# A graph network kernel: source lists held by partition, the aggregation passes written out, and two buffers for each hand-over in the dense attention stages

## The chip, the cores and the metric

One core of a Trainium2 chip runs the whole program. The metric is device time in microseconds (us) of one execution. The kernel before has a median of 13049.58 us over 3 runs.

## The reference

A graph of N = 6250 nodes with D = 64 features and E = 206250 edges, sorted by destination, goes through eight message-passing layers:

```python
# SAGE, three layers (ea = edge_attr @ emb)
msg = relu(x[src] + ea); agg = segment_sum(msg, dst) / count(dst)
x = relu(agg @ Wl + bl + x @ Wr)          # no relu in the third
# GIN, two layers
agg = segment_sum(edge_weight[:, None] * x[src], dst)
x = relu(agg @ W1.T) @ W2.T               # then rows normalised
# attention, three layers, 8 heads of 8
e = leaky_relu(alpha_s[src] + alpha_d[dst])
alpha = exp(e - max_over_dst(e)) / sum_over_dst
x = segment_sum(alpha * h[src], dst) + b
```

Between them lie residual additions, layer norms and a product with summed wide edge attributes.

## The kernel before

**Groups and blocks.** Edges are cut into NG = 231 groups of 896 (7 columns of 128 partitions). A pass adds all groups into a table of destinations in SBUF (`accT`). In the first two kinds of layer most groups are taken four at a time as a block, through a sorted or dense form of the adjacency, and the rest are "plain" groups: their source rows are gathered from DRAM by seven indirect DMAs of GpSimd (POOL) each. `sage_pass` runs 46 blocks of 13 pieces in its first call (`first_pass`, which also builds the blocks: it scatters the edges into bins, turns them and stores the adjacency) and 38 blocks with two plain groups each in the two later calls. `gin_pass` runs 46 blocks. `gat_pass`, the attention, has no blocks: all 231 groups are gathered, seven indirect DMAs each.

**Loops.** `over_blocks(body, B)` writes out the first UB = 6 blocks with Python integers, then runs a hardware loop (`Fori`) whose body holds 6 blocks, so that block numbers in it are registers, and then writes out the B % 6 that are left. Every engine has its own such loop. `gat_pass` is already written out in full (`steps`). `wait()` issues its semaphore waits and, where there was one, an increment of `s_passed` behind them.

```python
            def rest(fori):
                with fori(1, B // UB) as it:
                    for u in range(UB):
                        body(it * UB + u, u, it)
                for b in range(UB * (B // UB), B):
                    body(b, b % UB, b // UB)
```

**Source lists.** The indices of a plain group are a DMA of SyncE (SP) into `idx[s]` (L824, L1383), asked when the slot is free; POOL waits for it (`s_idx`). In `gat_pass` two groups are asked at once into a ring in `wgt` (`ask`, L2055), eight groups ahead. In `sage_pass` SP asks in a later call for 6 pieces of the stored adjacency (L853) first, and then for indices (L824) and attributes (L828).

**Order in a block.** `add_block` (L1119, L1457) adds a block's sum to `accT` and marks its end. In a later SAGE pass the vector engine (DVE) takes `plain_add` (L1128) in its order between the pieces: what it waits for holds up the pieces behind it.

**Dense stages.** Each handles NCH = 13 chunks of 512 nodes. `gat_dense(k, nxt)`: TensorE forms denominators into `bank[0]` (L1952), DVE takes the reciprocal (L1920) and multiplies (L1925) into `abuf`, ScalarE (ACT) adds the bias into `xbuf` (L1979); then, with `nxt`, TensorE makes scores and rows (L1769, L1529), ACT copies two score rows (L1776, L1777), DVE copies the values (L1786), sets 8 rows to one (L1787) and copies the table tile (L1788), which SP stores. In the last stage (`nxt` is None) DVE adds the residual (L1913) and does a layer norm (L1543 to L1551), whose square root is taken by ACT (L1555), and SP stores `out`. `gin_dense1` ends the GIN layers and does the same attention hand-over. Each buffer (`bank[0]`, `bank[1]`, `bank[4]`, `bank[7]`, `abuf`, `xbuf`, `tbuf`, `gbuf`) exists once. The chunks of `gat_dense` are hardware loops with the first one or two written out; those of `gin_dense1` are written out, but for SP's.

## Time and profile before

| | us |
|---|---|
| median of 3 runs | 13049.58 (13047.55 to 13057.02) |
| profiled execution, its own time | 13058.03 |
| its span, first to last instruction | 13056.2 |

| engine | busy us | share of the span |
|---|---|---|
| TensorE matmul (PE) | 9646.8 | 74% |
| TensorE weight load (PEld) | 8506.7 | 65% |
| GpSimd (POOL) | 8084.3 | 62% |
| VectorE (DVE) | 7856.8 | 60% |
| ScalarE (ACT) | 4419.9 | 34% |

No engine is near full over the whole span: the stages have different limits, and the shares are means over them. The granted TensorE clock is 0.679 of full speed in the mean; a granted 0.50 is 1.2 GHz, 1.00 is 2.4 GHz, and what lies between is a mix of the two.

### The profile page before, as it was taken

The numbers are of one execution on the slowest core, as the hardware profiler recorded it, in microseconds if no ns is written. First come the engines' busy times: TensorE is split into PE (matmuls) and PEld (weight loads), VectorE is DVE, ScalarE is ACT, GpSimd is POOL, SyncE is SP. The second block draws the span as 40 slices with busy tenths as digits, with TensorE's granted clock in tenths as the row PEclk, the third lists the DMA queues.
The fourth block names the chain that finished last, engine by engine and source line by source line (L and its number), as shares of the span: only waits on it lengthen the run. The fifth ranks groups of instructions, "written<-read, shape, count | busy, mean of one in ns | idle before, by whom it ended". The sixth has DMA issues, their size and how long they took to land. (4 is left out here: it accounts for less than half of the span.)

```text
span 13056.2 us, 279441 instructions
## 1 busy us (share of the span) xinstructions
PE 9646.8 (74%) x80887; PEld 8506.7 (65%) x80888; DVE 7856.8 (60%) x22966; ACT 4419.9 (34%) x9661; POOL 8084.3 (62%) x8266
## 2 busy tenths in 40 slices
PE   5888888887998997888666666666666666666665
PEld 4777777776887886888455555545555554555553
DVE  6766666666666662111466666666666666666666
ACT  2444444444333320000133333333333333333333
POOL 5555555553666664444177777747777765777773
PEclk9877777777999998989655555555555555555555
DMA  4555555554665666767243444424444433344442
GB/s 137 173 167 168 165 168 167 167 163 114 189 189 161 184 171 217 251 213 250 68 96 96 96 96 96 96 60 96 96 96 96 96 77 79 96 96 96 96 96 50
DMA packets 1402713, 1723.20 MB, mean 132 GB/s; under 512 B 392505, under 2 KB 1132980, under 8 KB 1400987
## 3 DMA queue, kind: packets, MB, share of 16 engines
q1 hardware_dynamic: 753754, 705.87, 18.5%
q10 hardware_dynamic: 384064, 707.19, 17.0%
q0 software_dynamic: 263424, 292.78, 12.5%
q8 instruction: 648, 10.62, 0.3%
q14 instruction: 823, 6.73, 0.2%
HBM read 1347.67 MB, written 357.22 MB: 131 GB/s over the span
## 5 line engine op out<-in xcount | busy, mean ns | idle before, releaser
L2085 POOL DMA_INDIRECT rows<-gat_table,wgt x2457 | 2344.0, 954 | 1309.7 <-issue 747.9
L2085 POOL DMA_INDIRECT Y<-gat_table,wgt x2394 | 2283.0, 954 | 729.6 <-issue 729.6
L912 POOL DMA_INDIRECT bins<-scratch,slots x1288 | 1283.0, 996 | 1211.2 <-DVE slots L1178 489.0
L979 PE MATMUL bank<-xT 112*64 112x120 f32 (+1 forms) x12688 | 1513.1, 282 | 0.0
L924 POOL DMA_INDIRECT rows<-node_table,idx x1106 | 1128.7, 1020 | 536.2 <-issue 331.9
L979 PEld LDWEIGHTS bank<-xT 112*64 112x64 f32 (+1 forms) x12688 | 1445.9, 148 | 12.1
L2098 PE MATMUL scores<-ident,rep 128*128 128x128 f32 x2436 | 611.0, 429 | 1107.5 <-ACT rep L2181 1107.5
L2098 PE MATMUL scores<-ident,scratch 128*128 128x128 f32 x2415 | 605.6, 428 | 1032.3 <-ACT scratch L2181 1032.3
L1268 ACT ACTIVATE xT<-xT 112x256 f32<-112x256 f32 x1586 | 657.6, 415 | 2063.5 <-DVE xT L1106 1582.4
L2139 PE MATMUL bank<-sel,msg 128*72 128x32 f32 x9702 | 1308.6, 309 | 0.0
L2139 PEld LDWEIGHTS bank<-sel,msg 128*72 128x72 f32 x9702 | 1215.6, 237 | 44.5
L2098 PEld LDWEIGHTS scores<-ident,rep 128*128 128x128 f32 x2436 | 471.9, 223 | 1163.8 <-ACT rep L2181 1163.8
L2098 PEld LDWEIGHTS scores<-ident,scratch 128*128 128x128 f32 x2415 | 467.6, 222 | 1088.2 <-ACT scratch L2181 1088.2
L1101 DVE TENSOR_TENSOR xT<-counts,xT 112x480 f32<-112x480 f32 x1586 | 1031.8, 651 | 184.1 <-PE bank L979 142.8
L2234 DVE CUSTOM_DVE_ANT_0 work<-scores,work 128x896 f32<-128x896 f32 x1041 | 1102.1, 1083 | 24.0 <-PE scores L2098 22.6
L969 PE MATMUL bank<-xT,work 112*128 112x120 f32 x4784 | 860.5, 337 | 313.9 <-ACT work L1274 264.5
L1106 DVE TENSOR_TENSOR xT<-scores,xT 112x256 f32<-112x256 f32 x1256 | 527.5, 420 | 915.8 <-PE scores L960 823.9
L969 PEld LDWEIGHTS bank<-xT,work 112*128 112x128 f32 x4784 | 759.0, 239 | 475.5 <-issue 462.4
L1394 POOL DMA_INDIRECT rows<-node_table,idx x658 | 623.9, 948 | 695.8 <-DVE msg L1443 250.9
L1254 ACT ACTIVATE work<-work,xT 112x128 f32<-112x128 f32 x2392 | 758.1, 388 | 28.7 <-DVE work L1111 26.2
L2125 PE MATMUL bank<-scratch,work 128*128 128x64 f32 x2772 | 739.7, 421 | 0.0
L2173 ACT ACTIVATE work<-work,subcol 128x896 f32<-128x896 int32 x696 | 681.7, 1026 | 32.0 <-DMA work<-in_dst_rows 31.6
(260 smaller groups left out, 19398.8 us busy)
## 6 DMA issues: line engine op xcount, KB each, us to landing
work<-in_dst_rows SPq DMA_DIRECT2D x693, 448.0 KB
xT<-bins ACTq DMA_DIRECT2D x1586, 119.0 KB
adj<-work ACTq DMA_DIRECT2D x598, 240.0 KB
work<-adj ACTq DMA_DIRECT2D x184, 780.0 KB
xT<-adj ACTq DMA_DIRECT2D x184, 780.0 KB
work<-near_table SPq DMA_DIRECT2D x988, 128.0 KB
near_table<-work SPq DMA_DIRECT2D x598, 128.0 KB
bins<-zeros ACTq DMA_DIRECT2D x46, 1547.0 KB
```

Of the source, the lines that this page charges most:

```text
L912: nc.gpsimd.indirect_dma_start(bins, bass.IndirectOffsetOnAxis(slots[u % 2][:, r * G + j:r * G + j + 1], 0), binf[r][:, j, :], None).then_ ...
L924: nc.gpsimd.indirect_dma_start(rows[s][:, k, 0:D], None, table, bass.IndirectOffsetOnAxis(idx[s][:, k:k + 1], 0)).then_inc(s_rows[s].handl ...
L969: last = nc.tensor.matmul(adj_sum[:, c * MW:(c + 1) * MW], turned[k % R][0:SL, c * P:(c + 1) * P], far_hot[k % RR][0:SL, c * MW:(c + 1) * ...
L979: last = nc.tensor.matmul(sums[u % SR][0:width, 0:MW], cellf[k % RR][0:SL, c, 0:width], far_hot[k % RR][0:SL, c * MW:(c + 1) * MW], start= ...
L1101: nc.vector.tensor_tensor(far_hot[s][0:SL, :].rearrange("p (c m) -> p c m", m=MW), bc(counts[0:SL, 1:MW + 1], [SL, PC, MW], 1), bc(payf[s] ...
L1254: last = nc.scalar.activation(w, w, ACT.Copy, scale=payf[s][0:SL, c, D + 2:D + 3])
L2085: nc.gpsimd.indirect_dma_start(rows[s][:, j, :], None, gat_table, bass.IndirectOffsetOnAxis(edge_sources[:, s * G + j:s * G + j + 1], 0)). ...
L2098: last = nc.tensor.transpose(score_banks[s % 2][:, j * P:(j + 1) * P], reps[s % 2][:, j, :], ident[:])
L2125: last = nc.tensor.matmul(edge[:, h * QUAD * 2 * H:(h * QUAD + n) * 2 * H], choice[s % RR][0:n * WIN, h * P:(h + 1) * P], avm4[0:n * WIN, ...
L2139: last = nc.tensor.matmul(wide[s % 2][0:ROW, 0:WIN], msg[s % R][:, j, :], sel[s % R][:, j, :], start=j == 0, stop=j == G - 1)
L2173: nc.scalar.activation(fars[s % 2][k], bufA[s % R][:].bitcast(I32), ACT.Square, bias=columns_of[s % 2][:, k:k + 1], scale=BIG).then_inc(q[ ...
L2234: nc.vector.tensor_tensor_reduce(out=fars[s % 2][k], in0=score_banks[s % 2][:, 0:GE], in1=fars[s % 2][k], scale=1.0, scalar=-3.0e38, op0=A ...
```

## The change

1. Source indices are laid out by partition once more (`src_cols`). The plain groups' lists are loaded once in the prologue (`listed`); before the attention, all lists are loaded over `wgt` during `gin_dense1`. The index DMAs of the passes, and POOL's waits for them, go.
2. `over_blocks` and POOL's loops are written out in full; `wait()` no longer increments `s_passed` where all counts are integers.
3. The chunk loops of the dense attention stages are written out and `bank[0]`, `bank[1]`, `bank[4]`, `bank[7]`, `abuf`, `xbuf`, `tbuf` and `gbuf` get a second buffer each; ACT activates one chunk ahead. Eight rows of ones in `accT` are set by POOL instead of DVE. DVE gets a wait for its own product (`mean_ready`) behind it.

```diff
             def rest(fori):
-                with fori(1, B // UB) as it:
-                    for u in range(UB):
-                        body(it * UB + u, u, it)
-                for b in range(UB * (B // UB), B):
+                for b in range(UB, B):
                     body(b, b % UB, b // UB)
...
-            if some:
+            if any(not isinstance(c, int) for s, c in some):
                 engine.sem_inc(s_passed.handle, 1)
...
-                        wait(po, (s_idx[s], 16 * lap + 16), (q["rows_free"], n - RR + 1))
+                        wait(po, (q["rows_free"], n - RR + 1))
                         for k in range(G):
                             nc.gpsimd.indirect_dma_start(rows[s][:, k, 0:D], None, table,
-                                                         bass.IndirectOffsetOnAxis(idx[s][:, k:k + 1], 0)
+                                                         bass.IndirectOffsetOnAxis(listed_of(n + g0, k), 0)
...
-            if due(16 * c):
-                ve.wait_ge(s_tab.handle, s_tab.at(16 * c))
-            ve.sem_inc(s_passed.handle, 1)
-            nc.vector.tensor_copy(chunk(accT, LO, c), flat(bank[4][LO, :]))
-            nc.vector.tensor_scalar(chunk(accT, slice(D, ROW), c), flat(zeros[D:ROW, :]), 1.0, None, ALU.add)
-            nc.vector.tensor_copy(gbuf[:], by_tile(bank[7], ROW)).then_inc(q["gtile_ready"].handle, 1)
+            if due(c - 1):
+                ve.wait_ge(s_gtab[c % 2].handle, s_gtab[c % 2].at(16 * (c // 2)))
+            nc.vector.tensor_copy(chunk(accT, LO, c), flat(score_of[c % 2][LO, :]))
+            nc.vector.tensor_copy(gbufs[c % 2], by_tile(row_of[c % 2], ROW)).then_inc(q["gtile_ready"].handle, 1)
...
                 @block.sync
                 def _(sp):
+                    sp.dma_start(edge_sources, A["src_cols"]).then_inc(s_sources.handle, 16)
                     attend_sp(sp)
...
-                        nc.vector.tensor_tensor(flat(abuf[LO, :]), flat(inverse), chunk(accT, LO, c), ALU.mult
+                        nc.vector.tensor_tensor(flat(means[c % 2]), flat(inverse), chunk(accT, LO, c), ALU.mult
                                                 ).then_inc(q["mean_ready"].handle, 1)
+                        ve.wait_ge(q["mean_ready"].handle, q["mean_ready"].at(c + 1))
                     mean(0)
-                    body(1)
-                    with ve.Fori(2, NCH) as c:
-                        body(c)
+                    for c in range(NCH):
+                        if c + 1 < NCH:
+                            mean(c + 1)
+                        attend_ve(ve, c) if nxt else finish(c)
...
-                    body(0)
-                    with ac.Fori(1, NCH) as c:
-                        body(c)
-                        if not nxt:
-                            root(ac, c)
+                    activate(0)
+                    for c in range(NCH):
+                        if c + 1 < NCH:
+                            activate(c + 1)
+                        if nxt:
+                            attend_act(ac, c)
+                        else:
+                            root(ac, c + 1)
...
+                if nxt:
+                    @block.gpsimd
+                    def _(po):
+                        for c in range(NCH):
+                            po.wait_ge(q["prod_ready"].handle, q["prod_ready"].at(c + 1))
+                            nc.gpsimd.memset(chunk(accT, slice(D, ROW), c), 1.0).then_inc(q["cleared"].handle, 1)
...
-                        po.wait_ge(s_idx[s // 2].handle, s_idx[s // 2].at(it * 16 + 16))
                         if due(g - GR + 1):
                             po.wait_ge(q["msg_ready"].handle, q["msg_ready"].at(g - GR + 1))
```

## Rows read from the trace of the kernel before

**Rows 1.** Windows: first SAGE pass, first attention pass, last dense stage.

```profile
core 0: us, PE busy (x) PEld busy (x) DVE busy (x) ACT busy (x) POOL busy (x), PEclk, DMA share, GB/s
69.30:3092.40 3023.10, 2412.48 (x23537) 2161.86 (x23537) 2045.70 (x3829) 1364.10 (x4004) 1664.96 (x1617) 0.80 0.56 165
...
6491.40:8565.30 2073.90, 1361.07 (x7623) 1208.76 (x7623) 1321.37 (x5086) 770.32 (x1387) 1542.36 (x1617) 0.50 0.40 94
...
12922.70:13056.20 133.50, 39.20 (x78) 10.24 (x78) 95.80 (x131) 42.84 (x50) 0.00 (x0) 0.50 0.05 12
```

**Rows 2.** Windows: first SAGE pass, 2 blocks, 2 blocks, 36 blocks.

```profile
277.30:399.30 122.00, 98.39 (x1024) 87.93 (x1024) 88.66 (x168) 59.14 (x174) 73.38 (x70) 0.85 0.60 177
399.30:525.30 126.00, 105.55 (x1024) 95.19 (x1023) 88.96 (x167) 59.15 (x174) 72.52 (x70) 0.78 0.59 172
525.30:2863.50 2338.20, 1894.67 (x18398) 1701.33 (x18398) 1598.25 (x2989) 1064.93 (x3132) 1300.25 (x1260) 0.79 0.56 167
```

**Rows 3.** Windows: second SAGE pass, 5, 32, 2 blocks; third, 4, 32 blocks.

```profile
3234.40:3334.70 100.30, 100.26 (x1464) 89.28 (x1463) 71.34 (x166) 32.45 (x76) 76.82 (x73) 1.00 0.72 196
3334.70:4002.30 667.60, 650.75 (x9296) 576.93 (x9294) 458.19 (x1048) 206.43 (x477) 451.40 (x445) 0.98 0.68 186
...
3562.30:3608.50 46.20, 43.54 (x590) 38.40 (x588) 29.19 (x66) 13.05 (x32) 28.37 (x28) 0.93 0.65 177
4121.10:4201.80 80.70, 80.66 (x1176) 71.88 (x1175) 57.08 (x134) 26.42 (x62) 59.56 (x59) 1.00 0.72 196
4201.80:4885.80 684.00, 657.88 (x9296) 583.29 (x9295) 459.57 (x1049) 205.81 (x477) 456.20 (x445) 0.97 0.66 181
```

**Rows 4.** Windows: first GIN pass, 3 blocks and 8 blocks.

```profile
5018.60:5058.10 39.50, 34.90 (x354) 34.65 (x354) 3.90 (x13) 0.00 (x0) 29.75 (x33) 1.00 0.84 275
5182.80:5290.80 108.00, 93.06 (x944) 92.41 (x944) 11.01 (x32) 0.00 (x0) 52.90 (x56) 1.00 0.78 254
```

**Rows 5.** Timeline: start of the third SAGE pass (start, us, what, [idle before]).

```profile
4069.98 1.83 PE L993 MATMUL scores<-emb,work 112*128 112x448 f32 x2 [1.65 <-DMA work<-in_attr]
4070.35 0.96 POOL L924 DMA_INDIRECT rows<-node_table,idx  x1 [13.19 <-DMA idx<-in_src]
...
4080.69 0.62 DVE L1128 TENSOR_TENSOR msg<-rows,scores 128x448 f32<-128x448 f32 x1 [10.82 <-DMA rows<-node_table,idx]
```

**Rows 6.** POOL in the first attention pass: its waits, its first gather.

```profile
POOL rows L2085 <- issue: 249.3, 818, 0.3
```

```profile
6493.59 0.94 POOL L2085 DMA_INDIRECT rows<-gat_table,wgt  x1 [273.93 <-DMA wgt<-in_src]
```

**Rows 7.** Attention dense stages: two timeline rows, one grouped row (one form).

```profile
8575.18 3.35 DVE L1920 RECIPROCAL scratch<-scores 64x512 f32<-64x512 f32 x1 [1.24 <-PE scores L1952]
8578.70 1.21 DVE L1925 TENSOR_TENSOR scratch<-scratch,accT 64x512 f32<-64x512 f32 x1 [0.18 <-DVE scratch L1920]
```

```profile
L1787 DVE TENSOR_SCALAR accT<-zeros 8x512 f32 x22 | 15.2, 692 | 0.3
```

**Rows 8.** Timeline: `gin_dense1` (first row), last dense stage.

```profile
6416.23 0.18 DVE L1550 RECIPROCAL st<-st 128x4 f32<-128x4 f32 x1 [0.27 <-ACT st L1555]
...
12941.90 3.35 DVE L1920 RECIPROCAL scratch<-scores 64x512 f32<-64x512 f32 x1 [0.31 <-DVE scratch L1551]
...
12994.02 1.22 DVE L1925 TENSOR_TENSOR scratch<-scratch,accT 64x512 f32<-64x512 f32 x1 [0.33 <-DVE scratch L1920]
...
12997.37 1.28 ACT L1555 ACT_TABLE_LOAD   x1
...
12998.90 0.18 DVE L1550 RECIPROCAL st<-st 128x4 f32<-128x4 f32 x1 [1.30 <-ACT st L1555]
...
13000.03 3.35 DVE L1920 RECIPROCAL scratch<-scores 64x512 f32<-64x512 f32 x1 [0.49 <-DVE scratch L1551]
...
13050.35 0.42 DVE L1913 TENSOR_TENSOR scratch<-scores,X 128x256 f32<-128x256 f32 x1 [2.39 <-DMA out<-scratch]
```

**Rows 9.** The page's DMA queues that fetch instructions (packets, MB, share).

```profile
q8 instruction: 648, 10.62, 0.3%
q14 instruction: 823, 6.73, 0.2%
```

More of the change, by code:

```diff
@@ L181, in build @@
         zeros = sb("zeros", [P, CH])
-        idx = [sb(f"idx{i}", [P, G], I32) for i in range(RR)]
+        idx = sb("idx", [P, G], I32)
+        listed = sb("listed", [P, LISTED * G], I32)
         rows = [sb(f"rows{i}", [P, G, ROW]) for i in range(RR)]
@@ L279, in build @@
         s_tab = sem("table_written")
+        s_gtab = [sem(f"attention_rows_stored{i}") for i in range(2)]
         s_out = sem("output_written")
         s_passed = sem("waits_passed")
-        s_idx = [sem(f"idx_loaded{i}") for i in range(RR)]
+        s_sources = sem("sources_listed")
         s_bA = [sem(f"bufA_loaded_or_row_kept{i}") for i in range(R)]
@@ L936, in _ @@
                             scatter(b, b)
-                    over_blocks(body, B)(po.Fori)
+                    for b in range(B):
+                        body(b, b % UB, b // UB)
                     for k in range(spares):
@@ L1479, in gin_pass @@
             sum_further(name, table, False, False)
-        def chunks(fori, body, link=None, peeled=1):
-            for c in range(peeled):
-                if link is not None:
-                    link.offset = c * link.per
-                body(c)
-                if link is not None:
-                    link.per = link.close()
-            with fori(peeled, NCH) as c:
-                if link is not None:
-                    link.offset = c * link.per
-                body(c)
-            if link is not None:
-                assert link.close() == link.per
-                link.sem.total = link.per * NCH
-        def a_chunk_behind(fori, lead, follow):
-            lead(0)
-            lead(1)
-            follow(0)
-            with fori(2, NCH) as c:
-                lead(c)
-                follow(c - 1)
-            follow(NCH - 1)
         LO = slice(0, D)
@@ L1965, in _ @@
                     denominators(0)
                     denominators(1)
-                    forward(0)
-                    with pe.Fori(2, NCH) as c:
-                        denominators(c)
-                        forward(c - 1)
-                    forward(NCH - 1)
+                    for c in range(NCH):
+                        if c + 2 < NCH:
+                            denominators(c + 2)
+                        forward(c)
                 @block.scalar
                 def _(ac):
-                    def body(c):
+                    through = "scored" if nxt else "nodes_ready"
@@ L1989, in _ @@
-                    if not nxt:
-                        root(ac, NCH)
+                        else:
+                            root(ac, c + 1)
+                if nxt:
+                    @block.gpsimd
+                    def _(po):
+                        for c in range(NCH):
+                            po.wait_ge(q["prod_ready"].handle, q["prod_ready"].at(c + 1))
+                            nc.gpsimd.memset(chunk(accT, slice(D, ROW), c), 1.0).then_inc(q["cleared"].handle, 1)
                 @block.sync
@@ L2067, in body @@
                                          ).then_inc(s_bA[s % R].handle, 16)
-                        if s % 2 == 0 and not (isinstance(g, int) and g + AHEAD >= ASKED):
-                            ask(*to(g, s, it, AHEAD))
-                    for g in range(0, AHEAD, 2):
-                        ask(g, g, 0)
                     steps(body, 0, NG)(sp.Fori)
-                    for k in range(RR):
-                        sp.wait_ge(s_idx[k].handle, s_idx[k].at(16 * slot_total(k, RR, ASKED // 2)))
                 @block.gpsimd
@@ L2319, in gat_pass @@
             s_ve.done(s_ve.total)
-            for s in range(RR):
-                s_idx[s].done(16 * slot_total(s, RR, ASKED // 2))
             for s in range(GR):
```

176 lines of the change are left out of this document (74 added, 102 removed).

## The prediction

> **What bounds the kernel now.** I read the timeline for the times of `add_block` (a block's end) and of the stages' first and last instructions, cut windows there, and then read in each stage which wait ends last. The chain that ended last covers only the last dense stage, so it prices that stage alone.
>
> The first SAGE pass takes 3023 us, the largest stage [rows 1]. Its period per block is the thing to see: 2338.2 / 36 = 64.95 us in the hardware loop, but 126.0 / 2 = 63.0 for the last two blocks written out ahead of it, and 122.0 / 2 = 61.0 for the two before those [rows 2]. The matmul count per block is the same. PE is busy 81% in the loop, DVE 68%: neither is full, and the block is a chain between them. The granted clock tells the first two apart from the rest (0.85 against 0.78 and 0.79, each a mix of 2.4 and 1.2 GHz); PE's busy time was lower there, 49.2 a block against 52.8 and 52.6.
>
> The later SAGE passes are full of matmuls while written out: 100.26 of 100.3 busy, 20.06 us a block; 20.18 in the third pass. Over the 32 blocks behind them the mean is 20.86 and 21.38 [rows 3]. The excess sits where the loops jump back: the two blocks around the second such place take 46.2 where two others take 40.1, and the clock dips there (0.93). GIN has 13.17 us a block written out and 13.50 in the loop [rows 4].
>
> An attention pass (2074 us) is POOL's: 1542 busy in 1617 gathers [rows 1], and its waits are 0.3 each, for nothing that the profile shows [rows 6]; 954 ns of gather and 0.3 of gap make 1.25, and 1617 of them 2021. No wait for an index list stops it but the first. Its PE, at 1.2 GHz all through, has slack. Dense attention chunks are DVE's chain; in the last stage ACT's two table loads a chunk stand in it [rows 8].
>
> **The change part by part.** All is measured in the profiled execution, own time 13058.0 (span 13056.2, 1.8 around it), which is 8.4 above the median of the runs.
>
> *First SAGE pass written out.* 36 blocks leave the loop. At the loop's clock the written-out block is 63.0, so 36 x 1.95 = 70.2 gained. At the clock of the very first blocks it would be 36 x 3.95 = 142; if the clock gives everything back, 0. I take 63.0, since 0.78 and 0.79 are the same mix, and the early blocks followed a stretch with little PE work.
>
> *Later SAGE passes.* 667.6 - 32 x 20.06 = 25.7 and 684.0 - 32 x 20.18 = 38.3: 64.0. Nothing is below these floors, as PE is busy without a gap there. By the Trainium skill, Runtime: NRT & Kernel Launch, section Instruction fetch mechanics, instructions are prefetched in order and a taken branch to a page not held stalls the engine until it is fetched; the trace agrees in these passes, some 6 us for a jump of all engines. By that rule alone the first SAGE pass and GIN, whose excess is spread over all blocks, would gain only at their jumps, and the sum would be 94 less.
>
> *GIN.* 35 looped blocks in each pass, (13.50 - 13.17) x 70 = 23.1. The gap is DVE's and PE's register work between the sums of one block and the next; POOL's index waits lie beside it.
>
> *Index lists in the SAGE passes.* At the start of the third pass POOL's first gather waits 13.2 us for its list, queued on SP behind the pieces; DVE stands in `plain_add` until the rows are there, 10.8 us, and the pieces behind it with it [rows 5]. The list in SBUF lets the gather start with the pass; then the attribute product is last (4069.98 + 1.83 = 4071.8), 8.9 earlier than 4080.7. PE had some work meanwhile, so I take 7 for each of the two later passes, 14, between 0 and 17.8. In steady state these lists are off the path (PE is full).
>
> *Attention passes.* The waits go, but POOL keeps its 1.25 a gather; only the 2.2 us from the stage's start (6491.4) to the first gather (6493.59) go: 2 x 3 = 6. SP's fewer issues free nothing that is late.
>
> *Rows of ones to POOL.* 692 ns off DVE per chunk [rows 7]. `gin_dense1` is bound by DVE: 13 x 0.69 = 9.0. POOL is idle there, and its memset has no row; it runs beside DVE unless they contend. As bounds: it costs nothing, or it holds DVE as long as DVE's own did, and then 27 us over the three stages are not gained. I take nothing, the next stage's gather being far behind it.
>
> *Two buffers in the two `gat_dense` stages with a next layer.* DVE is nearly full, so buffers add little: 13 x 0.69 = 9.0, and the second reciprocal, 1.24 behind the denominators [rows 7], comes 1.1 earlier. The gap from reciprocal to product shrinks from 0.33 (looped) to 0.18 (written out), which the new wait behind the product eats (0.17 taken, from like waits of DVE on itself). 10.1 a stage, 20.2. The new wait stands ahead of the copies of the chunk before, which nothing but DVE delays.
>
> *Last stage.* A chunk is 9.69: (13000.03 - 12941.90) / 6 [rows 8]. ACT loads a table ahead of each function, 1.28, so DVE waits 1.30 for the root where `gin_dense1`, written out and alternating copies with roots, has no load and waits 0.27 [rows 8]. Written out, I expect the same here: -1.03. The gaps 0.49 and 0.33 become 0.31 and 0.18 [rows 7, 8]: -0.33; the new wait +0.17. So -1.19 x 12 = 14.3, less 1.28 for the one load that stays, plus 2.39 for the last chunk's wait on the store of the one before, plus 1.1 at the start: 16.5. By the Trainium skill, ScalarE: Activation LUTs, section Table sets: the hidden batching unit, cheap functions such as identity and copy lie in every set, beside each expensive one; by it the loads would go too.
>
> *Prologue.* One more load issue, under 1 us, taken as nothing.
>
> Sum: 70.2 + 64.0 + 23.1 + 14 + 6 + 9.0 + 20.2 + 16.5 = 223.0. 13058.0 - 223.0 = 12835; less the 8.4, **12826** against the median.
>
> **The rivals.**
>
> *The clock takes the first pass back.* A denser PE gets more of 1.2 GHz and the block stays at 64.95. For it: the clock was 0.85 at the start and fell as work filled up. Against: two written-out blocks at 0.78 took 63.0. 12826 + 70 = 12896.
>
> *The first pass does better.* Blocks of 61.0, from a clock of 0.85 again or from the dropped increments behind waits (the written-out blocks of before still had them): 12826 - 72 = 12754.
>
> *The table loads stay*, one pair a chunk: 12 x 1.03 - 1.28 = 11 lost, 12837. Against: `gin_dense1`.
>
> *Contention of POOL's memsets with DVE*: up to 27 lost, 12853. By the Trainium skill, SBUF — State Buffer, section SBUF: two separate sides, the two share one port pair, an exclusive lock for a whole instruction; gathers that stretch beyond their usual 0.95 in the attention passes are of that kind, and no run here shows a memset.
>
> *Slower: the code is fetched too late.* Straight code is longer in DRAM. 1471 instruction packets, 17.35 MB [rows 9], for 279441 instructions are 62 bytes each: the loops' code is already fetched anew each time round, so the traffic stays. If each packet stalled an engine on the path by 223 / 1471 = 0.15 us, all would be lost; at 0.2 it would be 12826 + 294 = 13120. Against: the written-out blocks and the attention passes fetch the same way and show no such gaps.
>
> **How the numbers follow.** As forecast, 12790 to 12865 (with the loads or the memsets going wrong inside it): 0.62. Clock rival, 12865 to 12920: 0.16. Better first pass, 12730 to 12790: 0.16. Slower: 0.03. The rest, some other loss up to no change: 0.03. The range reaches to both neighbours' centres, 12750 to 12905. A measurement of this kernel tells 0.2% (26 us) from no change: faster 0.96, same 0.01, slower 0.03.
>
> **What the profile after would show.** Windows of the first pass at 63 us a block with a clock of 0.77 to 0.79; 20.1 to 20.2 in the later ones with no PE gap every sixth block; 13.2 in GIN; first gathers within 0.3 us of each pass's start; gathers still 1.25 apart, passes of 2072; no copy of a ones row on DVE in `gat_dense`, its chunks 0.8 shorter; two or so table loads in the last stage, its chunks at 8.5. The prediction is wrong if the first pass's blocks are not at 63, which is the largest and least certain term, or if the attention passes change length.

## The result, and the profile after

The changed kernel took 12557.73 us, median of 8 runs (12554.97 to 12568.50), beside 13056.55 us of 8 runs of the kernel before: a ratio of 0.9619, with a 95% interval from 0.9609 to 0.9630. That is 499 us saved where 223 were forecast, and 268 us below the predicted 12826, outside the range of 12750 to 12905. The profiled execution has a span of 12560.1 us, 496.1 less than before. Cut into stages by the same instructions in both traces (ends of blocks, first and last gathers), the 496 us lie here:

| stretch | before | after | gained | forecast |
|---|---|---|---|---|
| first SAGE pass, from the start of the program (69 us ahead of the pass) to its last block | 3086.4 | 2827.6 | 258.8 | 70.2 |
| second and third SAGE pass, first to last block | 768.0 + 782.6 | 733.5 + 733.5 | 83.6 | 64.0 |
| from a pass's last block to the next one's first, SAGE 2, SAGE 3, GIN 1, GIN 2 | 451.6 | 425.3 | 26.3 | 14 |
| the two GIN passes, first to last block | 601.6 + 602.3 | 578.8 + 575.1 | 50.0 | 23.1 |
| GIN's last block to the first attention gather (`gin_dense1`) | 201.1 | 185.6 | 15.5 | 9.0 + 2 |
| three attention passes, first to last gather | 6101.7 | 6098.7 | 3.0 | 0 |
| between them (two `gat_dense`) | 146.4 + 143.4 | 126.8 + 126.4 | 36.6 | 20.2 + 4 |
| last gather to the end | 171.3 | 148.7 | 22.6 | 16.5 |

No stage lost. Every forecast but that of the gathers was too small, and the first pass holds 189 of the 273 us that were missing. These are the windows of the changed kernel that answer to [rows 2] to [rows 4]: two blocks, two blocks and 36 blocks of the first pass; then the second and the third SAGE pass, the second GIN pass and the first attention pass, whole.

```profile
core 0: us, PE busy (x) PEld busy (x) DVE busy (x) ACT busy (x) POOL busy (x), PEclk, DMA share, GB/s
270.40:387.20 116.80, 92.36 (x1024) 82.70 (x1024) 88.53 (x168) 59.01 (x174) 71.76 (x70) 0.91 0.63 185
387.20:505.90 118.70, 100.69 (x1024) 90.10 (x1024) 88.44 (x168) 59.29 (x175) 71.96 (x70) 0.83 0.62 182
505.90:2622.10 2116.20, 1740.32 (x18397) 1563.50 (x18397) 1591.34 (x2989) 1065.31 (x3133) 1296.93 (x1260) 0.87 0.62 184
...
2968.65:3702.12 733.47, 733.46 (x10759) 658.27 (x10757) 523.18 (x1215) 238.14 (x553) 574.99 (x521) 1.00 0.71 195
3788.46:4521.97 733.51, 733.50 (x10759) 658.30 (x10757) 523.10 (x1214) 238.12 (x553) 575.11 (x520) 1.00 0.71 194
5298.70:5873.80 575.10, 513.18 (x5213) 509.51 (x5213) 57.88 (x181) 0.00 (x0) 292.76 (x305) 1.00 0.78 255
6059.40:8092.30 2032.90, 1332.33 (x7444) 1182.19 (x7445) 1300.70 (x4998) 763.32 (x1368) 1540.41 (x1617) 0.50 0.40 95
```

A block of the first pass takes 2116.2 / 36 = 58.8 us, not 63.0, with the same DVE work (1591 us against 1598 in [rows 2]) and a granted clock of 0.87 where it was 0.79. Look at the first two rows: these blocks were written out in the kernel before too, and they took 61.0 and 63.0 there. Writing out cannot have shortened them; something else in the change did. The later SAGE passes take 733.5 / 37 = 19.82 a block, below what I had called their floor of 20.06. PE is busy all through them, but POOL is at its limit there too: it waits for nothing but its 0.3 us "issue" before each gather, up to the last one, which in SAGE 2 ends 10 us after the last block's sum. In the attention pass the gathers are as they were: POOL's waits are again 0.3 us each "for issue".

```profile
POOL rows L2030 <- issue: 249.0, 817, 0.3
```

And POOL's only waits in the second SAGE pass of the changed kernel (2951 to 3712 us):

```profile
POOL rows L925 <- issue: 165.2, 542, 0.3
```

The first gathers come at once, as forecast: one row at the start of the third SAGE pass, where 13.19 us of waiting stood in [rows 5], and one at the start of the first attention pass; the second row's 177 us lie ahead of the stage.

```profile
3752.48 0.96 POOL L925 DMA_INDIRECT rows<-node_table,listed  x1 [0.96 <-POOLq L1541]
...
6059.42 0.95 POOL L2030 DMA_INDIRECT rows<-gat_table,wgt  x1 [177.25 <-POOLq L1761]
```

The dense attention stages answer to [rows 7, 8]. First two reciprocals of a `gat_dense` stage, then a chunk of the last stage.

```profile
8157.31 3.33 DVE L1887 RECIPROCAL scratch<-scores 64x512 f32<-64x512 f32 x1
8157.79 1.15 POOL L1952 MEMSET accT<- 8x512 f32 x1 [4.72 <-PE scores L1908]
8160.67 1.21 DVE L1891 TENSOR_TENSOR scratch<-scratch,accT 64x512 f32<-64x512 f32 x1
8161.92 1.22 DVE L1746 COPY accT<-bank 64x512 f32<-64x512 f32 x1
8162.96 0.46 DVE L1747 COPY work<-bank 128x288 f32<-128x288 f32 x1
8163.35 3.33 DVE L1887 RECIPROCAL scratch<-scores 64x512 f32<-64x512 f32 x1
...
12481.47 0.18 DVE L1512 RECIPROCAL st<-st 128x4 f32<-128x4 f32 x1 [0.27 <-ACT st L1517]
12482.14 3.35 DVE L1887 RECIPROCAL scratch<-scores 64x512 f32<-64x512 f32 x1
...
12490.17 3.35 DVE L1887 RECIPROCAL scratch<-scores 64x512 f32<-64x512 f32 x1
```

A chunk of `gat_dense` is 6.04 us (8157.31 to 8163.35) and one of the last stage 8.03 (forecast: 8.5). From the end of the reciprocal (8157.31 + 3.33 = 8160.64) to the product it feeds there are now 0.03 us; in [rows 7, 8] the same gap was 0.18 and 0.33, and I had reckoned with 0.18 for a written-out stage. This small gap is where the search for the missing 273 us starts.

### The profile page after: what moved, and what is told of

It is laid out like the page before. It is cut to its first block and busy times, and to the rows that moved or that the text cites. A ratio compares the mean times of both kernels' runs of the same rounds, so it can differ in the third digit from the quotient of the medians.

```text
span 12560.1 us, 243468 instructions
## 1 busy us (share of the span) xinstructions
PE 9400.8 (75%) x80887; PEld 8300.6 (66%) x80888; DVE 7797.1 (62%) x22927; ACT 4395.8 (35%) x9638; POOL 8210.0 (65%) x8293
## 5 line engine op out<-in xcount | busy, mean ns | idle before, releaser
L913 POOL DMA_INDIRECT bins<-scratch,slots x1288 | 1314.1, 1020 | 965.7 <-issue 676.0
L981 PE MATMUL bank<-xT 112*64 112x120 f32 (+1 forms) x12688 | 1474.0, 278 | 0.0
L925 POOL DMA_INDIRECT rows<-node_table,listed x1106 | 1216.9, 1100 | 338.7 <-issue 337.8
L981 PEld LDWEIGHTS bank<-xT 112*64 112x64 f32 (+1 forms) x12688 | 1403.6, 145 | 11.7
L1103 DVE TENSOR_TENSOR xT<-counts,xT 112x480 f32<-112x480 f32 x1586 | 1028.2, 648 | 105.7 <-issue 91.4
L1383 POOL DMA_INDIRECT rows<-node_table,listed x658 | 632.4, 961 | 641.4 <-DVE msg L1432 256.4
L971 PE MATMUL bank<-xT,work 112*128 112x120 f32 x4784 | 781.6, 314 | 243.4 <-ACT work L1274 242.8
L971 PEld LDWEIGHTS bank<-xT,work 112*128 112x128 f32 x4784 | 682.9, 219 | 396.8 <-ACT work L1254 364.5
```

The source lines that it names most:

```text
L913: nc.gpsimd.indirect_dma_start(bins, bass.IndirectOffsetOnAxis(slots[u % 2][:, r * G + j:r * G + j + 1], 0), binf[r][:, j, :], None).then_ ...
L925: nc.gpsimd.indirect_dma_start(rows[s][:, k, 0:D], None, table, bass.IndirectOffsetOnAxis(listed_of(n + g0, k), 0)).then_inc(s_rows[s].han ...
L971: last = nc.tensor.matmul(adj_sum[:, c * MW:(c + 1) * MW], turned[k % R][0:SL, c * P:(c + 1) * P], far_hot[k % RR][0:SL, c * MW:(c + 1) * ...
L981: last = nc.tensor.matmul(sums[u % SR][0:width, 0:MW], cellf[k % RR][0:SL, c, 0:width], far_hot[k % RR][0:SL, c * MW:(c + 1) * MW], start= ...
L1103: nc.vector.tensor_tensor(far_hot[s][0:SL, :].rearrange("p (c m) -> p c m", m=MW), bc(counts[0:SL, 1:MW + 1], [SL, PC, MW], 1), bc(payf[s] ...
```

## What the small gap is

A gap of the same kind shows between engines. Two instructions of a piece in the first SAGE pass, before: DVE joins, ACT takes over.

```profile
1207.17 0.42 DVE L1106 TENSOR_TENSOR xT<-scores,xT 112x256 f32<-112x256 f32 x1 [3.61 <-PE scores L960]
...
1207.72 0.42 ACT L1268 ACTIVATE xT<-xT 112x256 f32<-112x256 f32 x1 [2.34 <-DVE xT L1106]
```

And after:

```profile
1205.38 0.42 DVE L1108 TENSOR_TENSOR xT<-scores,xT 112x256 f32<-112x256 f32 x1
...
1205.84 0.42 ACT L1268 ACTIVATE xT<-xT 112x256 f32<-112x256 f32 x1 [8.63 <-DMA bins<-zeros]
```

Before, ACT starts 0.13 us behind DVE's end (1207.59 to 1207.72); after, 0.04 (1205.80 to 1205.84). In the source two things differ at this hand-over: before, this block lies in the hardware loop, so its wait is against a register, and `wait` adds an increment of `s_passed` behind it. The run `inc_all` below puts the increment back and leaves the counts integers, and its gap is 0.13 again (1259.328 to 1259.457), so the increment alone is enough. With the increment, the records show the wait as an instruction of its own ahead of the one that does the work; without it, the wait is part of the instruction that does the work. The trace's instruction records of this hand-over to ACT, with start in us, ns, operation and semaphores (before, below it after, and last `inc_all`):

```
1207.623   17 EVENT_SEMAPHORE  $S[180]>= $S[107]++
1207.721  417 ACTIVATE         $S[181]++

1205.840  417 ACTIVATE         $S[177]>= $S[178]++

1259.360   17 EVENT_SEMAPHORE  $S[177]>= $S[109]++
1259.457  417 ACTIVATE         $S[178]++
```

$S[107], in `inc_all` $S[109], is the counter of passed waits. In my prediction this stood only as half a sentence in a rival. So the theory to test was:

- **Hand-over theory:** most of what I missed is this increment, some 0.1 us at each hand-over, in the SAGE and GIN passes.
- **Lists theory:** the list loads that went had slowed every block.
- **Loop theory:** writing out is worth far more than 1.95 us a block.

## The experiments

All times of stages below are from one profiled execution each. The kernel before took 13021 us (median) on the chip of the first four runs and 13051 and 13052 on those of the others; the attention passes, 2025 against 2033 us each between first and last gather, make some 25 of these 30. Stages are therefore compared with each other, not totals across chips.

**All increments back, in the changed kernel** (`inc_all`).

```diff
-            if any(not isinstance(c, int) for s, c in some):
+            if some:
                 engine.sem_inc(s_passed.handle, 1)
...
                         ve.wait_ge(q["ids_split"].handle, q["ids_split"].at(b + 1))
+                        ve.sem_inc(s_passed.handle, 1)
...
                         ve.wait_ge(q["bins_hot"].handle, q["bins_hot"].at(b + 1))
+                        ve.sem_inc(s_passed.handle, 1)
```

> The changed kernel, with the increment put back behind every wait of the SAGE and GIN passes on all five engines (and behind the two waits of DVE on itself in the split of the sources); passes still written out, lists still in SBUF, dense stages as changed. Hand-over theory: what was mis-sized is this increment; with it a wait is an instruction of its own ahead of the one that waits, without it the wait on a constant is part of that instruction, some 0.1 us earlier at each hand-over, and PE's shorter gaps raise its granted clock. By it the first SAGE pass goes from 58.5 us a block back to 62 to 63, with a clock near 0.79 instead of 0.87, GIN from 13.01 to 13.15, the later SAGE passes from 19.84 to about 20.1, and the total to 12740 to 12780. Lists theory (the loads of lists took SP and DMA time from every block): the block stays at 58.5 and the total within 15 us of 12558.

Measured: 12713.24 us, ratio to before 0.9765 (0.9749 to 0.9782). The 36 blocks:

```profile
518.72:2740.67 2221.95, 1823.58 (x18397) 1641.03 (x18397) 1598.51 (x2990) 1065.02 (x3132) 1314.11 (x1260) 0.82 0.58 175
```

61.7 us a block and a clock of 0.82; the later SAGE passes 741.1 and 741.5, GIN 602.3 and 600.7. That is most of the way back, a little short of what the hand-over theory had asked for (62 to 63 a block, a clock near 0.79, a total of 12740 to 12780). The lists theory is out. The first pass up to its last block takes 130 us more than in the changed kernel (2957.7 to 2827.6), the four later passes 7.6, 8.0, 23.5 and 25.6. In the SAGE passes this isn't the whole account: the ways behind them, to the first block of the next pass, get shorter, 75.1 us where they were 86.3, and 106.3 where they were 114.6; so from first block to first block SAGE 2 takes 816.2 (819.8 without increments) and SAGE 3 847.8 (848.1). What the increments cost lies in the first pass and in GIN. The pages count 255415 instructions with the increments and 243468 without: 11947 more. The whole span is 12707.0 against 12560.1, 147 more; as this chip runs the three attention passes in 24 us less, the increments cost some 171.

By the Trainium skill, Perfetto Trace Analysis, section Identifying Dependency Chains, instructions that wait on several engines may have an EventSemaphore instruction with further conditions ahead of them; the trace agrees, as the changed kernel keeps such records on DVE (one with two conditions, 50 ns, at 1205.400).

**Loops back, in the changed kernel** (`looped`): `over_blocks` as before, POOL left written out.

> The changed kernel with the passes of all engines but POOL back in hardware loops of six blocks (so their waits inside the loops are against registers and have their increments again; the first six and the last two blocks have none). Lists in SBUF and dense stages as changed. Hand-over theory: blocks in the loop 64 to 65 us, blocks 0 to 5 of the first pass, which have no increments, 58.3 as in the changed kernel; the later SAGE passes dip every sixth block again, GIN 13.5; total 12820 to 12880. Loop theory (jumps and register work alone, my forecast): the same place, so this run sizes parts one and three of the change: before minus 13056 to this is what lists and dense stages gave, expected 80 to 110 us beyond any effect of POOL being written out. Lists theory: 60 us a block even in the loop, total below 12750.

Measured: 12867.31, ratio 0.9879 (0.9863 to 0.9896). Blocks 0 to 5, which are written out, and the 36 in the loop:

```profile
212.52:503.55 291.03, 234.10 (x2556) 209.31 (x2556) 221.00 (x416) 147.79 (x435) 182.38 (x177) 0.90 0.62 186
503.55:2852.94 2349.39, 1885.88 (x18399) 1695.13 (x18399) 1598.80 (x2990) 1065.96 (x3133) 1328.73 (x1260) 0.79 0.55 166
```

58.2 us a block in front of the loop (291.03 / 5), 65.3 in it, in the same kernel with the same lists. So it is neither the lists nor POOL's code; GIN is back at 600.2 and 595.9. The total is 154 us under the kernel before on the same chip, where I had put 80 to 110 on lists and dense stages: the dense attention stages gave 75, the ways from the last block of a pass to the first of the next 48, and the written-out blocks of the first pass, without increments now, 31.

**Writing out alone, in the kernel before** (`before_unrolled`): in `over_blocks` the loop becomes `for b in range(UB, B)`, and nothing else changes.

> The kernel before with nothing changed but the passes written out on all engines; increments behind waits, list loads and dense stages as before. My forecast's own step alone: 63.0 us a block in the first SAGE pass, 20.06 and 20.18 in the later ones, 13.15 in GIN; 157 us off, 12900. Hand-over theory: the same, since the increments stay. Loop theory (writing out gives the whole 6.4 us a block): 58.5 us a block, 12710.

Measured: 12841.97, ratio 0.9861 (0.9844 to 0.9877), 179 us where my forecast for this step had 157. (The stages of the two profiled executions, which lay 9 us under and 8 us over their medians, add up to 196.) By stages it was off both ways. The later SAGE passes gave 24.6 + 39.3 = 63.9, forecast 64.0. GIN gave nothing: 602.3 and 602.4, after 601.6 and 602.3. The first pass gave 132.8 up to its last block, 121.7 of it in the 36 blocks, forecast 70.2. The windows say why: three blocks of the first pass, one by one, and two of GIN.

```profile
519.71:582.80 63.09, 53.15 (x512) 47.85 (x512) 44.37 (x84) 29.58 (x87) 36.48 (x35) 0.77 0.57 173
582.80:642.90 60.10, 47.45 (x514) 42.69 (x512) 44.38 (x84) 29.58 (x87) 36.74 (x35) 0.90 0.59 178
642.90:703.90 61.00, 49.98 (x513) 44.75 (x512) 44.33 (x84) 29.47 (x87) 36.75 (x35) 0.84 0.59 178
...
4834.49:4847.64 13.15, 11.63 (x118) 11.55 (x118) 1.38 (x4) 0.00 (x0) 9.80 (x12) 1.00 0.83 270
4847.64:4862.45 14.81, 13.30 (x118) 13.21 (x118) 1.29 (x4) 0.00 (x0) 11.15 (x13) 0.88 0.74 244
```

Equal work takes 60 to 63 us, with a granted clock from 0.90 to 0.77. The kernel before had shown both kinds of block ahead of its loop, 61.0 and 63.0 [rows 2], and I took one for the rule and the other for a start-up effect; the 36 blocks are a mixture, 61.57. In GIN a written-out block with increments takes 13.15, but every third or fourth falls to a clock of 0.88 and takes 14.81 (13 of the 45 periods of the first pass). My [rows 4] were cut from stretches of 3 and 8 blocks in which no such block lay.

**The lists loaded by group again, in the changed kernel** (`lists_back`).

```diff
+                        wait(sp, (s_rows[s], 16 * G * lap))
+                        sp.dma_start(lists[s][:], A["src"][ds(n + g0, 1), :, :].rearrange("o p j -> (o p) j")
+                                     ).then_inc(s_idx[s].handle, 16)
...
-                        wait(po, (q["rows_free"], n - RR + 1))
+                        wait(po, (s_idx[s], 16 * lap + 16), (q["rows_free"], n - RR + 1))
```

> The changed kernel with the list loads by group put back in the SAGE and GIN passes: one load on SP and one wait on POOL for each group, and the sources of a binned block read in the old order. No increments behind waits, passes written out. Hand-over theory: 58.5 us a block and the clock at 0.87; only the starts of the later SAGE passes get later, 7 and 14 us, total 12575 to 12590. Lists theory: 60 to 63 us a block, total over 12640.

Measured: 12560.67, ratio 0.9641 (0.9625 to 0.9657). The 36 blocks take 2122.1 (58.9 a block), the later passes 734.4 and 732.4, GIN 578.7 and 575.0: steady state is untouched. (The total is under the expected 12575 to 12590 because this chip is the one with the shorter attention passes.) The way from one pass to the next grows by 7.2, 12.2 and 5.9 us ahead of SAGE 2, SAGE 3 and the first GIN pass. Where the increments are in, the same ways differ by more: from `before_unrolled` to `inc_all`, whose lists are in SBUF, by 9.7, 22.8 and 13.7.

**The increments on one engine each, in the changed kernel** (`inc_pe`, `inc_ve`, `inc_ac`), as in `inc_all` but in that engine's waits alone.

> The changed kernel, with the increments back behind PE's waits alone in the SAGE and GIN passes. With all engines' increments back, a block of the first pass took 61.7 us and a GIN block 13.15 with a clock dip every third or fourth; the question is which engine's hand-overs it was. If the 3.2 us a block are spread by how often an engine is released last: PE stood waiting 5.3 us a block for ACT and 4.4 for DVE in the changed kernel, so PE has about a third of the hand-overs, block 59.5 to 60. The later SAGE passes, where PE is full: their 0.2 us a block (19.84 to 20.05) is PE's own queue, so all of it comes back here. GIN: PE's queue too, 13.10 to 13.15.

> The changed kernel, with the increments back behind DVE's waits alone in the SAGE and GIN passes. By the hand-over theory DVE has the dearest one (138 ns from the event to the operation, against 98 on ACT, in the trace before), and it stands in each piece's chain twice: half of the 3.2 us a block or more, block 60 to 60.5. The later SAGE passes stay at 19.84, as DVE is off their path. GIN stays at 13.01 unless DVE's sum releases PE late.

> The changed kernel, with the increments back behind ACT's waits alone in the SAGE and GIN passes. ACT's hand-over is 98 ns and it issues two loads a piece behind such waits: a quarter to a third of the 3.2 us a block, block 59.3 to 60. SAGE passes two and three and GIN as in the changed kernel.

| | instructions more | span | 36 blocks | SAGE 2, SAGE 3 | GIN 1, GIN 2 |
|---|---|---|---|---|---|
| changed kernel | | 12560.1 | 2116.2 | 733.5, 733.5 | 578.8, 575.1 |
| PE | 1669 | 12565.2 | 2133.0 | 730.2, 730.1 | 575.0, 574.7 |
| DVE | 2613 | 12686.3 | 2178.0 | 744.0, 744.0 | 602.7, 602.8 |
| ACT | 5134 | 12639.5 | 2174.8 | 734.4, 733.5 | 577.1, 576.7 |
| all | 11947 | 12707.0 | 2221.9 | 741.1, 741.5 | 602.3, 600.7 |

DVE's cost most, 61.8 us in the 36 blocks, where the trace has 1764 more wait records on DVE; ACT's cost 58.6 with 2088 more, PE's 16.8 with 828 more. PE's are less than the third I expected, ACT's more (60.4 us a block, expected at most 60), DVE's as expected (60.5). The three add up to 137.2 where all together cost 105.7, so they are not shares of one sum. Each of the three is one run. One of my expectations was plainly wrong: the later SAGE passes and GIN lose nothing by PE's increments, which even gain 3.3 us a pass in SAGE. GIN loses by DVE's. The later SAGE passes get 10.5 us longer by DVE's from first to last block, but the ways behind them 10.3 and 9.6 shorter (76.0 and 105.0), so from first block to first block they take 820.0 and 849.0, as in the changed kernel (819.8 and 848.1). POOL shows why: these are its rows in SAGE 2, first the changed kernel's (2951 to 3712 us), then DVE's run (3028 to 3757).

```profile
L925 POOL DMA_INDIRECT rows<-node_table,listed x542 | 597.1, 1102 | 165.2 <-issue 165.2
```

```profile
L933 POOL DMA_INDIRECT rows<-node_table,listed x540 | 559.8, 1037 | 168.6 <-issue 163.1 <-DVE msg L1138 5.5
```

In the changed kernel a gather takes 1102 ns in the mean and the last one ends 10 us after the last block's sum; the last plain group's rows are waited for, and with them the end of the pass:

```profile
3702.12 0.27 DVE L1121 TENSOR_TENSOR accT<-accT,bank 64x120 f32 x1 [0.65 <-DVE accT L1140]
...
3715.57 0.62 DVE L1130 TENSOR_TENSOR msg<-rows,scores 128x448 f32<-128x448 f32 x1 [9.12 <-DMA rows<-node_table,listed]
```

In DVE's run a gather takes 1037 and the last ends 31 us ahead of the last block's sum. In GIN DVE has four such waits a block, and their increments decide between 13.01 and 13.20 us (13.15 with all engines' increments) and with it how often the clock falls, 12 of 45 blocks against 2:

```profile
3043.12:3787.13 744.01, 740.18 (x10761) 658.34 (x10758) 522.93 (x1215) 238.15 (x553) 548.15 (x529) 1.00 0.69 192
4712.17:5314.83 602.66, 533.33 (x5216) 529.66 (x5216) 58.58 (x180) 0.00 (x0) 289.66 (x306) 0.97 0.75 244
```

That is DVE's run, the second SAGE pass and the first GIN pass. PE's work in GIN is longer (533.3 us against 516.5) at a lower clock (0.97 against 0.99). Why the blocks themselves take 744.0 and not 733.5 in a pass in which PE is busy 99.5% these rows don't tell, since the ends of matmuls are modelled and a wait inside such a stretch is not seen.

**Work on PE that nothing uses, in the changed kernel's first pass** (`fill22`).

```diff
+            def fill(n):
+                if first_pass:
+                    for _ in range(n):
+                        nc.tensor.matmul(bank[6][96:P, 0:P], ident16[:, 96:P], ident16[:], start=True, stop=True)
...
+                        fill(2)
                         wait(pe, (q["weighed"], qn + 1), (q["far_hot_ready"], qn + 1), (q["adj_out_ready"], qn))
...
+                        fill(2)
                         wait(pe, (q["near_ready"], qn + 1) if first_pass else (s_row[s], 16 * lap + 16), (q["joined"], qn - JR + 1))
```

> The changed kernel, with work on PE that nothing uses: in the first SAGE pass two matmuls of 128x128 bf16 by 32 columns ahead of each piece's product with its nodes, and two ahead of each piece's adjacency, where PE stands waiting 9.7 us a block. They cost some 0.1 us each, 4 x 13 x 0.1 = 5 us a block if none of them falls into the waits, and about nothing where it does. Theory: the granted clock follows PE's gaps (0.79 with 81% busy, 0.87 with 82%, 1.00 in the later passes, which have none), so the clock goes over 0.92, the block to 56 to 58 and the total 15 to 90 us under the changed kernel. Rival, that of my forecast: a denser PE gets more of 1.2 GHz; then the clock stays or falls and the block is 59 to 63, the total 20 to 160 us over.

Measured: 12570.23, ratio 0.9632 (0.9616 to 0.9648), beside 0.9619 of the changed kernel.

```profile
510.19:2623.05 2112.86, 1956.29 (x20270) 1625.76 (x20269) 1591.81 (x2989) 1073.32 (x3133) 1300.24 (x1260) 0.89 0.63 184
```

PE is busy 93% instead of 82%, and the clock goes from 0.87 to 0.89, short of the 0.92 that the theory asked for; the block stays at 58.7. Neither expectation came true: the total is 12.5 us over the changed kernel's, and the interval of the ratio holds 0.9619, so no difference is shown. So the clock does not fall when PE gets denser, which was my forecast's rival and the reading behind its 63.0, but filling the gaps buys next to nothing either. The difference of 0.02 is small; the changed kernel with lists by group (`lists_back`) has 0.86. By the Trainium skill, TensorE: Matmul & The Clock Gate, section Part 1: The HAM clock gate, the clock is set by how busy PE has been lately; the sign agrees here (denser, 0.87 to 0.89). In the increment runs the order is not that of PE's busy share: 82% busy at 0.87 in the changed kernel, 82% at 0.82 in `inc_all`, 83 to 84% at 0.84, 0.82 and 0.83 with one engine's increments.

**Dense stages: the rows of ones on DVE again, in the changed kernel** (`ones_dve`).

```diff
             nc.vector.tensor_copy(chunk(accT, LO, c), flat(score_of[c % 2][LO, :]))
+            nc.vector.tensor_scalar(chunk(accT, slice(D, ROW), c), flat(zeros[D:ROW, :]), 1.0, None, ALU.add)
...
-                            nc.gpsimd.memset(chunk(accT, slice(D, ROW), c), 1.0).then_inc(q["cleared"].handle, 1)
```

> The changed kernel with the rows of ones of the dense stages written by DVE again, 692 ns a chunk, and no memset on POOL. My forecast's step: 13 x 0.69 = 9.0 us more in each of the three stages that have a next layer, 27 in all. If POOL's memsets (1.16 us each on POOL in the changed kernel, beside DVE) cost DVE something, less than 9.0 comes back per stage.

Measured, one run: 12592.02; `gin_dense1` 196.9 after 185.6, the two `gat_dense` 137.6 and 137.1 after 126.8 and 126.4: 10.7 to 11.3 a stage, more than 9.0.

```profile
8180.25 1.22 DVE L1887 TENSOR_TENSOR work<-scratch,accT 64x512 f32<-64x512 f32 x1
8181.50 1.22 DVE L1746 COPY accT<-bank 64x512 f32<-64x512 f32 x1
8182.73 0.69 DVE L1747 TENSOR_SCALAR accT<-zeros 8x512 f32<-8x512 f32 x1
8183.43 0.46 DVE L1748 COPY scratch<-bank 128x288 f32<-128x288 f32 x1
```

From copy to copy it is 1.93 us with the 8-partition instruction between them and 1.04 without (8161.92 to 8162.96 above): the two copies overlap by 0.18, and neither overlaps it. Its price is 0.89, not its duration of 0.69. POOL's memsets, 1.16 us each, cost DVE nothing: 24 of the 26 in the two `gat_dense` stages lie beside a reciprocal, as at 8157.79 above; the reciprocals of these stages take 3334 ns in the mean, and 3340 in this run, with no memset. No memset lies beside a copy of 64x512 for more than 0.02 us, so that pair is not shown. By the Trainium skill, SBUF — State Buffer, section SBUF: two separate sides, the lock on the shared ports holds for a DVE operation in a two-port mode, or for one with two SBUF inputs against a POOL operation that reads SBUF. A memset reads nothing and the reciprocal has one input, TensorE's result; the trace agrees, as a reciprocal beside a memset takes no more time than one without. My rival had taken the lock without its conditions.

**Dense stages written out, without increments, in the kernel before** (`dense_out_plain`): each `Fori` over chunks becomes a `for`, the ten increments of `s_passed` in these stages go; single buffers, rows of ones on DVE.

> The kernel before with its dense attention stages alone written out, and no increments behind their waits; one buffer for each hand-over, rows of ones on DVE, ACT in its old order. The changed stages took 126.6 us from the last gather of a pass to the first of the next, against 146.4 and 143.4 before, and the last one 148.7 from the last gather, against 171.3. If hand-overs are the mis-sized term here too: the last stage's part all comes from writing out (table loads and DVE's own waits), 150 to 153 here; of the other stages' 18, 9.0 are the rows of ones and the remaining 9 the writing out, so 136 here. If the second buffers give it instead: 165 or more in the last stage, 143 in the others.

Measured, one run: 13023.96. The last stage takes 150.3 (before 171.3, changed kernel 148.7), with one table load. A reciprocal, its product and the next chunk's reciprocal:

```profile
12951.34 3.35 DVE L1914 RECIPROCAL scratch<-scores 64x512 f32<-64x512 f32 x1
12954.72 1.22 DVE L1918 TENSOR_TENSOR scratch<-scratch,accT 64x512 f32<-64x512 f32 x1
...
12959.24 3.35 DVE L1914 RECIPROCAL scratch<-scores 64x512 f32<-64x512 f32 x1
```

The small gap is 0.03 here too, with single buffers and the order of before, so it comes with the increments' going. A chunk takes 7.90, less than the changed kernel's 8.03: in the last stage the second buffers, with DVE's new wait, give no shorter chunk. The kernel before had these two rows in its last stage:

```profile
L1979 ACT ACT_TABLE_LOAD x12 | 15.4, 1283 | 72.8 <-DVE scratch L1925 72.8
L1555 ACT ACT_TABLE_LOAD x12 | 15.4, 1283 | 0.2
```

And the changed kernel:

```profile
L1517 ACT ACT_TABLE_LOAD x1 | 1.3, 1283 | 0.0
```

The `gat_dense` stages take 141.6 and 140.0, not the 136 expected. Of their 36.6 us, writing out and increments gave 4.8 + 3.4, the second buffers with ACT's new order and DVE's new wait (the step to `ones_dve`) 4.0 + 2.9, the rows of ones 10.8 + 10.7. The first two are no more than rough: the same dense code took 146.4 and 143.4 in the kernel before and 143.3 and 144.7 in `before_unrolled`. Writing out and the increments were not parted in the dense stages.

**A version with PE's increments where they helped** (`pe_events`), in SAGE 2, SAGE 3 and GIN, and beside it the changed kernel once more (`after_again`).

> A version meant to be faster than both: the changed kernel, with the increments behind PE's waits kept in the second and third SAGE pass and in GIN, and left out in the first pass and on all other engines. With them on PE alone the later SAGE passes took 730.2 and 730.1 us against 733.5 and 733.5, and the first GIN pass 575.0 against 578.8 with no clock dip, while the first SAGE pass lost 17. If that holds, 10 us under the changed kernel (0.08%); if it was chance, within 3 us of it.

> The changed kernel once more, unchanged, to stand beside the version with PE's increments on the same chip: 12550 to 12575 us, the later SAGE passes 733.5 each.

Measured: 12551.45 (12546.17 to 12558.27, ratio 0.9618, 0.9605 to 0.9631) beside 12557.95 (12556.92 to 12562.78, ratio 0.9624, 0.9610 to 0.9637). The stages repeat what `inc_pe` showed: 730.6, 730.1, 575.1 and 574.7, beside 734.3, 733.4, 578.7 and 575.0. In the totals it is 6.5 us, 0.05%, with intervals that overlap: a version no worse, and not shown to be better as a whole.

## Why the prediction was wrong, point by point

*The first SAGE pass* is the step that failed: "the written-out block is 63.0, so 36 x 1.95 = 70.2". Two things were wrong in it. The block that it took as a measure stood at one of several granted clocks (0.77 to 0.90); the mean over the four periods of [rows 2], 62.0, would have come nearer the 61.6 that `before_unrolled` shows (121.7 us). And the increments, which the diff drops from just these waits, stood in no term of the sum. They are worth 130 us from the start of the program to the pass's last block. The rival "the first pass does better" named them beside the clock and priced the two at 2 us a block; the increments alone are 2.9, on top of the 3.4 for writing out. So its 12754 was still 196 too high.

*The reading of the clock* was wrong in sign. I wrote that the clock "fell as work filled up" and built a rival on it, with a chance of 0.16. In the first pass a shorter block went with a higher clock: 0.79 in the loop (64.95 us), 0.82 written out (61.6), 0.87 without increments (58.8), and 0.89 with PE filled up (58.7). PE's gaps alone don't order the clock: they are 10.4 us a block in the changed kernel and 9.7 to 10.1 in the runs with one engine's increments, whose clock is lower. (In GIN it is not so simple, see below.) How much of the 2.9 us an increment-free block gains is the clock's and how much the hand-overs' own is open. The usual short blocks of the two kernels, 60.5 and 58.3 at 0.84 and 0.85, differ by 2.2, which would leave 0.7 to the clock; but of the 2.9 between `inc_all` and the changed kernel 2.3 are longer busy time of PE (50.7 against 48.3 us a block, the same matmuls at 0.82 and 0.87) and 0.6 are gaps. That the increments are the cause is shown; by which of the two ways they act is not.

*Later SAGE passes*: 64.0 forecast for writing out, 63.9 measured; the "floor" was none, as dropping the increments took another 15.6 off from first to last block, in passes that show PE busy without a gap. They gained nothing by it as a whole: the 15.6 came back as 19.5 in the ways behind them, where POOL's last gathers are waited for. POOL, which I had left out of these passes' limits, is one. The rule from the Trainium skill, Runtime: NRT & Kernel Launch, section Instruction fetch mechanics, agrees here (the gain lies at the jumps) and does not describe the first pass, where each looped block of the kernel before takes 64.4 to 66.5 and each written-out one 58.0 to 63.9, not only those at a jump. Of the 94 us that I had put on this rule (70.2 + 23.1, so rather 93), the first pass's part came, and more; GIN's did not.

*GIN*: 23.1 forecast for writing out; it gave nothing, since the shorter block met the lower clock more often, which my two windows without such a block hid. The 50 us that came are the increments', by `inc_all` 49.1.

*Index lists*: 14 forecast, 25.3 by `lists_back`: 7.2 ahead of SAGE 2, 12.2 ahead of SAGE 3, and 5.9 ahead of the first GIN pass, which I had left out. The late first gather is as I described it, but the 12.2 lie above my bound of 8.9 a pass, so it is not the whole: with lists by group the last gather of SAGE 2 also ends 4 us later against the last block (14.1 against 10.0).

*Attention passes*: right; they change by 3 us in 6100.

*Dense stages*: all of them gained more than forecast. How much of it the second buffers gave is not shown by itself; in the last stage the chunk got no shorter by them. The gap from the reciprocal to the product that waits for it is 0.03, where I took 0.18, again the increment, and I charged the new wait with 0.17, while the next DVE operation starts 0.04 behind the product; the row of ones costs 0.89, not 0.69; the table loads went as forecast, 24 to 1.

*Code fetch* as the slower rival: no sign of it, q14's packets fell from 823 [rows 9] to 567 with the instructions.

```profile
q14 instruction: 567, 4.64, 0.1%
```

## What to carry to other kernels

Price each instruction that a diff removes, the ones that only count too: list how many of the waits between engines on a chain of hand-overs carry one, and take the difference of two gaps of the trace, one with and one without, as the price of one on that chain. Compare stages from first block to first block, as what a pass seems to lose can come back behind it. Where a stretch shows several periods for equal work and several clocks with them, take the mean over many periods and treat none of them as the rule. And when a window is called full of matmuls, don't call its time a floor, for their ends are modelled.

## What the hardware showed unexpectedly

- An increment behind a wait costs about 0.1 us where the wait ends last: 0.13 against 0.04 from DVE to ACT, 0.18 against 0.03 from DVE to itself. Over all such waits of the 36 blocks it was less, 0.035, 0.028 and 0.020 us for each one on DVE, ACT and PE.
- A shorter period can meet the lower clock more often. GIN blocks of 13.49 us (loop), 13.15 (written out) and 13.01 (no increments), with the same work on PE, fell to it about every ninth, every third or fourth, and twice or not at all in a pass of 45. What decides it is not settled.
- Increments behind PE's waits alone shortened both later SAGE passes by 3.3 us, in two kernels (`inc_pe` and `pe_events`). Why is open.
- Gathers of POOL that wait for nothing took 1102 ns in the mean in the second SAGE pass of the changed kernel, 1037 in DVE's increment run and 946 as the median of the first attention pass of the kernel before, where all 92 that took over 1000 lie beside one product of DVE with two SBUF inputs (L2264). No run took that product away.
- Two copies of DVE in a row overlap by 0.18 us; with an operation over 8 other partitions between them none overlaps, and it costs 0.89 us instead of its own 0.69.
